# First context chunk rounded from PSUM, early splits reordered, key and value weight stores issued earlier

**Profile.** How to read it: one execution, slowest core, us unless ns; L and a number is a source line. 1 busy time by engine, 2 the same in 40 slices (tenths; PEclk the granted TensorE clock), 3 DMA queues, 4 the chain that set the end, 5 groups by cost and what they waited for, 6 DMA issues and landing times.

```text
span 879.4 us, 17390 instructions
## 1 busy us (share of the span) xinstructions
PE 846.4 (96%) x6331; PEld 787.1 (90%) x6331; DVE 574.4 (65%) x1530; ACT 440.6 (50%) x1023; POOL 348.7 (40%) x362
## 2 busy tenths in 40 slices
PE   3999999999999999999999999999999999998997
PEld 2989999999999999999999999999977689887885
DVE  7355556566586878755575665777777657656885
ACT  4565554645546465544545545445525424434552
POOL 5623624645353574646355344313301310003442
PEclk9999999999999999999999999999999999999999
DMA  7356336465566767766675664797577767932310
GB/s 220 130 174 202 112 136 222 162 212 212 203 241 229 258 221 238 249 214 216 231 239 191 235 218 154 269 345 248 187 274 301 307 244 285 349 133 96 96 49 25
DMA packets 71109, 183.04 MB, mean 208 GB/s; under 512 B 6336, under 2 KB 19568, under 8 KB 65008
## 3 DMA queue, kind: packets, MB, share of 16 engines
q1 hardware_dynamic: 70928, 181.90, 58.4%
q10 hardware_dynamic: 96, 0.02, 0.0%
HBM read 130.00 MB, written 50.86 MB: 206 GB/s over the span
## 4 chain that ended last, share of the span: by engine, by line
PE 77%; DVE 8%; DMA 6%; issue 4%; ACT 3%; POOL 1%; SPq 0%; DVEq 0%; ACTq 0%; POOLq 0%
PE pJ L1656 14%; PE pJ L1657 13%; PE pJ L1658 13%; PE pV L1786 7%; PE pS L1764 3%; PE pT L1772 3%; PE pS L1772 3%; PE pS L1656 2%; PE pT L1764 2%; PE pS L1657 2%; PE pS L1658 2%; DMA w_split<-wkst 2%; PE pX L1687 1%; PE pV L1656 1%; DMA WS<-w_split 1%
## 5 line engine op out<-in xcount | busy, mean ns | idle before, releaser
L1656 PE MATMUL pJ<-WV,XT 128*128 128x256 f32 x544 | 158.6, 292 | 0.1
L1657 PE MATMUL pJ<-WV,XT 128*128 128x256 f32 x544 | 153.8, 283 | 0.0
L1658 PE MATMUL pJ<-WV,XT 128*128 128x256 f32 x544 | 153.7, 283 | 0.0
L862 ACT ACTIVATE SP<-SP,xneg 128x768 f32<-128x768 f32 (+1 forms) x96 | 85.8, 896 | 120.7 <-DVE xneg L1239 120.7
L1656 PE MATMUL pJ<-XT,WK 128*128 128x384 f32 (+1 forms) x384 | 127.9, 333 | 6.4 <-issue 3.2
L1658 PE MATMUL pJ<-XT,WK 128*128 128x384 f32 (+1 forms) x384 | 125.9, 328 | 0.0
L1657 PE MATMUL pJ<-XT,WK 128*128 128x384 f32 (+1 forms) x384 | 125.9, 328 | 0.0
L1135 DVE TENSOR_TENSOR KT<-pJ,KT 128x384 fp32r<-128x384 f32 x96 | 51.0, 534 | 91.7 <-ACT KT L839 91.2
L1656 PEld LDWEIGHTS pJ<-WV,XT 128*128 128x128 f32 x544 | 104.1, 191 | 0.9 <-DVE KT L1135 0.4
L1657 PEld LDWEIGHTS pJ<-WV,XT 128*128 128x128 f32 x544 | 104.2, 192 | 0.0
L1658 PEld LDWEIGHTS pJ<-WV,XT 128*128 128x128 f32 x544 | 104.0, 191 | 0.0
(11 more groups left out here) (381 smaller groups left out, 2154.1 us busy)
## 6 DMA issues: line engine op xcount, KB each, us to landing
WS<-w_split SPq DMA_DIRECT2D x14, 2048.0 KB, 8.2
WV<-wv_split SPq DMA_DIRECT2D x20, 1024.0 KB, 7.5
WK<-wk_split SPq DMA_DIRECT2D x40, 512.0 KB, 4.4
w_split<-wkst SPq DMA_DIRECT2D x40, 512.0 KB, 3.5
w_split<-wvst SPq DMA_DIRECT2D x40, 512.0 KB, 4.0
XA<-w_split SPq DMA_DIRECT2D x4, 2048.0 KB, 13.0
xraw<-in_ctx SPq DMA_DIRECT2D x7, 768.0 KB, 6.3
wk_split<-WK SPq DMA_DIRECT2D x8, 512.0 KB, 4.1
```

The source lines that it names most:

```text
L862: ac.activation(SP[:, I % 2, h, 0:w], SP[:, I % 2, h, 0:w], ACT.Exp, bias=xneg[:, I % 2, h:h + 1], scale=XSC, accum_out=total).then_inc(c_ ...
L1656: te.matmul(dst, a(HI), b(HI), start=start, stop=False)
L1657: te.matmul(dst, a(HI), b(LO), start=False, stop=False)
L1658: return te.matmul(dst, a(LO), b(HI), start=False, stop=stop)
```

**Timings so far.**

- median of 3 runs: 880.55 us (879.76 to 883.33)
- profiled execution, its own time: 881.18 us
- its span: 879.4 us
- TensorE (PE) matmul busy: 846.4 us, 96%
- VectorE (DVE) busy: 574.4 us, 65%
- ScalarE (ACT) busy: 440.6 us, 50%
- GpSimd (POOL) busy: 348.7 us, 40%
- chain that ended last: PE 77%, DVE 8%, DMA 6%, issue 4%, ACT 3%
- TensorE busy, from 0 to 15.1 us: 4.46 us
- TensorE busy, from 40 to 60 us: 18.29 us

**Reference program.**

```python
x = x + xattn(ctx_1024, layernorm(x), mask, g1, b1, g2, b2, Wq, Wkv, Wout)
x = x + attn(layernorm(x), qw, kw, vw, ow)
x = x + ffn(layernorm(x), ...)

def xattn(x, latents, mask, g1, b1, g2, b2, Wq, Wkv, Wout):   # 16 heads of 64
    xn = layer_norm(x, g1, b1)                     # (2, 2048, 512)
    ln_lat = layer_norm(latents, g2, b2)           # (2, 128, 512)
    q = ln_lat @ Wq                                # inner size 1024
    kv = concatenate([xn, ln_lat], axis=1) @ Wkv
    k, v = split(kv, 2, axis=-1)
    weight = softmax(where(mask, q k^T / 8, -max)) # per head
    out = weight v
    return out @ Wout
```

**Modification.**

- `first_chunk` writes both the unrounded tile and its high part from PSUM with one `tensor_scalar` each, where a `tensor_copy` had rounded it from SBUF; it is called for k = 0, 1 and for k = 2, 3 apart, with `nmr` between them.
- The normalization of chunk 0 is a `scalar_tensor_tensor` in place of a `tensor_scalar`.
- GpSimd's `rsqrt` of chunk 1 comes ahead of the low part of key weights 0.
- ScalarE's early list is reordered; the splits of key and query weights 2 come last.
- TensorE turns latent 3 ahead of chunk 0, does three filling matmuls (`occupy`) ahead of queries 0, has the turns of k = 2, 3 in the middle of queries 0, and starts keys 0 when k = 0, 1 are split, with two filling matmuls and the wait for the rest in the middle.
- SyncE issues the stores of key weights 0 and 1 and value weights 0 among the loads, where they had stood behind all of them.

```diff
--- before.py
+++ after.py
@@ -500,8 +500,11 @@
             load_chunk(2)
             load_wq(2)
             load_wk(2)
+            keep_wk(0)
             load_wv(1)
+            keep_wv(0)
             load_wq(3)
+            keep_wk(1)
             load_wv(2)
             sp.dma_start(rope[:, 0, :], rope_cos).then_inc(d_rope, 16)
             sp.dma_start(rope[:, 1, :], rope_sin).then_inc(d_rope, 16)
@@ -516,9 +519,6 @@
                     load_piece(2 * j)
                     load_piece(2 * j + 1)
                 if I == 0:
-                    keep_wk(0)
-                    keep_wv(0)
-                    keep_wk(1)
                     load_wk(3)
                 if I + 2 < PAIRS:
                     keep_wk(I + 2)
@@ -675,9 +675,9 @@
             for k in range(KD):
                 pool.wait_ge(c_lh, k + 1)
                 gp.tensor_tensor(XL[:, LO, k, :], xtmp[:, k % 2, 0:T2], XL[:, HI, k, :].bitcast(F32), ALU.subtract).then_inc(c_ll, 1)
+            rsqrt(rstd, mv, 3, c_stat, 2, c_rstd)
             pool.wait_ge(c_wkh, 1)
             gp.tensor_tensor(WK[:, 0, LO], wkst[:, 0], WK[:, 0, HI].bitcast(F32), ALU.subtract).then_inc(c_w0, 1)
-            rsqrt(rstd, mv, 3, c_stat, 2, c_rstd)
             wq_lo(1)
             wk_lo(1)
             for k in range(KD):
@@ -913,19 +913,19 @@
                     last = ac.activation(dst, pL[k % 2][:, 0:T2], ACT.Identity, bias=vec[:, Kb2 + k:Kb2 + k + 1],
                                          scale=vec[:, Kg2 + k:Kg2 + k + 1])
                 last.then_inc(c_lh, 1)
-            wv_hi(0)
             act.wait_ge(c_lh, KD)
             ac.activation(XT[:, 0, HI, :, 0:P], XL[:, HI, :, 0:L].bitcast(F32), ACT.Copy)
-            wq_hi(1)
             act.wait_ge(c_ll, KD)
             ac.activation(XT[:, 0, LO, :, 0:P], XL[:, LO, :, 0:L].bitcast(F32), ACT.Copy).then_inc(c_lat0, 1)
-            wk_hi(1)
-            query_hi(0)
+            wv_hi(0)
             act.wait_ge(c_rstd, 2)
             act.wait_ge(s_nmr, 1)
             for t in range(3):
                 last = ac.activation(xraw1[:, t, :], xraw1[:, t, :], ACT.Identity, bias=nmr[:, t:t + 1], scale=rstd[:, t:t + 1])
             last.then_inc(c_norm1, 1)
+            query_hi(0)
+            wq_hi(1)
+            wk_hi(1)
             key_hi(0, 0)
             x_hi(1, 0)
             x_hi(1, 1)
@@ -936,13 +936,13 @@
             query_hi(1)
             key_hi(1, 0)
             key_hi(0, 1)
-            wk_hi(2)
-            wq_hi(2)
             value_hi(0, 1)
             exps(0, 0)
             exps(0, 1)
             value_hi(0, 2)
             key_hi(1, 1)
+            wk_hi(2)
+            wq_hi(2)
 
             for I in range(ITERS):
                 n, step, G = I + 1, steps_of(I), I // 2 + 1
@@ -1148,21 +1148,17 @@
                     last = ve.bn_aggr(mv[:, t, :], st[:, t, :])
                 last.then_inc(c_stat, 1)
 
-            def first_chunk():
-
-                for half_ in range(2):
-                    ks = (2 * half_, 2 * half_ + 1)
-                    for k in ks:
-                        dve.wait_ge(c_xt, k + 1)
-                        last = ve.tensor_scalar(xtmp0[k], pT[:, k % 2, 0:256], vec[:, Kg1 + k:Kg1 + k + 1],
+            def first_chunk(ks):
+
+                for k in ks:
+                    dve.wait_ge(c_xt, k + 1)
+                    for dst in (xtmp0[k], XT[:, 0, HI, k, P:CWID]):
+                        last = ve.tensor_scalar(dst, pT[:, k % 2, 0:256], vec[:, Kg1 + k:Kg1 + k + 1],
                                                 vec[:, Kb1 + k:Kb1 + k + 1], ALU.mult, ALU.add)
-                        last.then_inc(c_x0, 1)
-                    dve.wait_ge(c_x0, ks[1] + 1)
-                    for k in ks:
-                        last = ve.tensor_copy(XT[:, 0, HI, k, P:CWID], xtmp0[k])
-                    link(last)
-                    for k in ks:
-                        low(XT[:, 0, LO, k, P:CWID], xtmp0[k], XT[:, 0, HI, k, P:CWID]).then_inc(c_x0l, 1)
+                    last.then_inc(c_x0, 1)
+                dve.wait_ge(c_x0, ks[1] + 1)
+                for k in ks:
+                    low(XT[:, 0, LO, k, P:CWID], xtmp0[k], XT[:, 0, HI, k, P:CWID]).then_inc(c_x0l, 1)
 
             def lat_stats(src):
                 for b in range(B):
@@ -1313,7 +1309,8 @@
             lat_normal().then_inc(c_latn, 1)
             dve.wait_ge(c_rstd, 1)
             for t in range(2):
-                last = ve.tensor_scalar(xraw[:, t, :], xraw[:, t, :], mv[:, t, 0:1], rstd[:, t:t + 1], ALU.subtract, ALU.mult)
+                last = ve.scalar_tensor_tensor(xraw[:, t, :], xraw[:, t, :], mv[:, t, 0:1], rstd[:, t:t + 1].broadcast_to([P, D]),
+                                               ALU.subtract, ALU.mult)
             last.then_inc(c_norm0, 1)
             dve.wait_ge(d_raw1, 16)
             for t in range(3):
@@ -1324,9 +1321,10 @@
                 last = ve.bn_aggr(mv[:, t, :], st[:, t, :])
             last.then_inc(c_stat, 1)
             dve.wait_ge(s_vec, 1)
-            first_chunk()
+            first_chunk((0, 1))
             dve.wait_ge(c_rstd, 2)
             ve.scalar_tensor_tensor(nmr[:, 0:3], mv[:, 0:3, 0], -1.0, rstd[:, 0:3], ALU.mult, ALU.mult).then_inc(s_nmr, 1)
+            first_chunk((2, 3))
             dve.wait_ge(c_wvh, 1)
             low(WV[:, 0, LO], wvst[:, :, :], WV[:, 0, HI]).then_inc(c_wv0, 1)
             query_lo(0)
@@ -1661,6 +1659,11 @@
             pe.wait_ge(s_ident, 2)
             te.transpose(pX[:, 0:48], vrow[:, :], ident[0:48, 0:48]).then_inc(s_vt, 1)
             pe.wait_ge(s_vec, 1)
+            def occupy(bank, weights, moving, n):
+
+                for _ in range(n):
+                    te.matmul(bank, weights, moving, start=True, stop=True)
+
             def x_turn(C, k):
                 e = 4 * C + k - 4
                 bank, src = pX, xraw
@@ -1687,6 +1690,8 @@
                     last = te.transpose(bank[:, P * t:P * t + P], src[:, t, P * k:P * k + P], ident[:, :])
                 last.then_inc(c_xt, 1)
 
+            first_q = WQs[:, 0, HI, :, :].rearrange("p k n -> p (k n)")
+
             def job_bank(name):
                 j = job[name]
                 if j >= 2:
@@ -1709,6 +1714,9 @@
                 else:
                     pe.wait_ge(c_wql, p)
                 for k in range(KD):
+                    if p == 0 and k == 2:
+                        x_turn(0, 2)
+                        x_turn(0, 3)
                     last = product(bank[:, 0:T2], lambda s: WQs[:, p % 2, s, k, :], lambda s: XL[:, s, k, :], k == 0, k == KD - 1)
                 last.then_inc(c_j, 1)
 
@@ -1721,9 +1729,15 @@
                     pe.wait_ge(c_wkl, n)
                 elif q == 0:
                     pe.wait_ge(c_w0, 2)
-                if n % PAIRS == 0:
+                if n == 0 and q == 0:
+                    pe.wait_ge(c_lat0, 1)
+                    pe.wait_ge(c_x0l, 2)
+                elif n % PAIRS == 0:
                     x_ready(C)
                 for k in range(KD):
+                    if n == 0 and q == 0 and k == 2:
+                        occupy(pS[:, 0, :], WQs[:, 0, HI, 0, :], first_q, 2)
+                        pe.wait_ge(c_x0l, KD)
                     last = product(bank[:, 0:w], lambda s: WK[:, n % 2, s, k, :], lambda s: XT[:, C % 4, s, k, 0:w], k == 0, k == KD - 1)
                 last.then_inc(c_j, 1)
 
@@ -1817,11 +1831,11 @@
             latent(0)
             latent(1)
             latent(2)
+            latent(3)
             x_turn(0, 0)
             x_turn(0, 1)
-            latent(3)
-            x_turn(0, 2)
-            x_turn(0, 3)
+            pe.wait_ge(c_wqh, 1)
+            occupy(pS[:, 0, :], WQs[:, 0, HI, 0, :], first_q, 3)
             queries(0)
             project_keys(0, 0)
             x_turn(1, 0)
@@ -1893,11 +1907,6 @@
                     rows(pJ[:, 0, :], OT, 0, 1, 4, False, True).then_inc(s_y, 1)
                 if I + 2 < PAIRS:
                     queries(I + 2)
-
-            def occupy(bank, weights, moving, n):
-
-                for _ in range(n):
-                    te.matmul(bank, weights, moving, start=True, stop=True)
 
             def turn_rows(src, b, ready, count):
```

**Predicted.** TensorE, hardly idle from about 50 us, was taken as the bound. The head's 4.5 us and the store wait's 1.6 us make 6.1 us, less 0.3 us for new waits: 874.8 us predicted, range 871.5 to 878.5 us.

**Outcome.** Run time went down by 0.76%.

The changed kernel takes 874.10 us (median of 7, 872.08 to 875.84) against 880.55 us before (7 runs, 879.08 to 883.42): a ratio of 0.9924, 95% interval 0.9909 to 0.994, or about 6.5 us less. Its profiled execution took 874.96 us, with a span of 873.2 us against 879.4 us.

What follows compares the result with a forecast made beforehand.

Steps and rivals of the forecast that it cites:

- What is saved in the head reaches the end: Whole kernel: TensorE hardly idles from about 50 us, so time saved in the head should reach the end almost whole.
- The head gives 4.5 us: Kernel's head: the first key product should end near 21 us in place of 25.50 us, gaining 4.5 us.
- Half of the key product was no longer to wait for the last column groups: First key product on TensorE: its first halves no longer wait for chunk 0's last tiles; no size of its own given.
- Rounding straight from PSUM: VectorE, chunk 0: four casts go, four PSUM passes of about 0.5 us come, about 2 us less on VectorE.
- The normalization in another form: VectorE, chunk 0: the 2.36 us normalization, stretched beside GpSimd, should lose about 1 us.
- The filling matmuls were to bring the higher clock sooner: TensorE's head: five fillers and the earlier start should raise the clock sooner; fillers cost 1 to 2 us, mostly idle time.
- The wait for the store costs 1.6 us: ScalarE waits 5.33 us before the third key weights; early stores and a later split should save TensorE about 1.6 us.

**Why the prediction was right.**

The forecast was 874.8 us, and 874.1 us was measured. The main cause is that TensorE, which has next to no slack from about 50 us on, gets through its first 50 us sooner. Its start of the third query product moved from 60.23 to 53.30 us, 6.93 us, by three parts. The first key product is split into halves, which is worth about 2.3 us. The last part of context chunk 0 is ready 0.9 us sooner. And ScalarE's wait for a store is gone, which is worth about 2.7 us. The rest is that TensorE's matmuls and transposes in the head run at the higher clock sooner, part of which the split itself brings about; the parts overlap and were not all taken singly.

- **What is saved in the head reaches the end.** This held: 6.93 us at 60 us, 6.5 us in the medians.
- **The head gives 4.5 us.** The forecast was that the first key product would end near 21 us in place of 25.50 us. It ended at 21.70 us, 3.80 us sooner. At the first value product the gain was 4.31 us (26.42 to 22.11 us), as the transposes between the two ran at the higher clock as well. The parts were told less well than their sum:
  - Half of the key product was no longer to wait for the last column groups. This held, and is the largest part of the head; the forecast gave it no size of its own. With the product again in one piece, and no filling matmuls, the kernel took 876.53 us, and the first value product started 2.26 us later than in the kernel without the filling matmuls alone. It works twice. Half is done when the last column group comes. And TensorE has its clock at 2.4 GHz for the rest, after little idle time, where the product in one piece ran nearly all at 1.2 GHz. With the split start (and `nmr` made earlier) put alone into the kernel before, 1.80 to 2.00 us were gained (879.02 us); there TensorE still idled 2.17 us between the halves, and its clock fell.
  - Rounding straight from PSUM was to take about 2 us off VectorE. This failed. With the casts put back alone the kernel took 874.35 us, and the key product's second half started at 20.18 us, where the changed kernel had 20.38 us. The long cast rows of the kernel before (2.12 us for two) were for the most part no cost of a cast: two took 0.50 us with GpSimd idle. The rest of them was a wait for GpSimd. The last column group still came about 0.9 us sooner (21.22 to 20.33 us). VectorE started chunk 0 later (14.15 against 13.73 us), and the gain lies in its second pair of column groups, 2.69 us in place of 3.94 us. In the traces this goes with GpSimd's 3.93 us of idle time beside that pair, which the new order on ScalarE makes; no run tried that order by itself. The Trainium skill's page "SBUF — State Buffer", section "SBUF: two separate sides", says that VectorE and GpSimd share one port pair, and that it is given to one of them for a whole instruction where VectorE runs in a two-port mode or reads two inputs from SBUF. The trace agrees, with 0.76 us for a pair of subtractions with GpSimd idle and 1.58 to 1.85 us beside GpSimd's subtraction of 128x512.
  - The normalization in another form was to become about 1 us shorter. This failed: it took 2.89 us where it had taken 2.36 us, still beside GpSimd's subtractions. In the traces of the other runs the new form took 2.42 to 2.92 us and the old one 2.50 us, so no trace shows a gain of that size.
  - The filling matmuls were to bring the higher clock sooner. This was true and worth nothing: they moved the rise from near 19.8 to near 15.5 us, and without them the kernel took 873.83 us. The key product's second half started at 20.38 us either way, because VectorE set that.
- **The wait for the store costs 1.6 us.** The mechanism was right and the size too small: with the stores late and the split of the third key weights back in its old place the kernel took 877.30 us, and TensorE's third query product came 2.73 us later, beyond what its head had lost. The term counted TensorE's one idle time (1.62 us) and left out what follows it: about 1 us more in the key product and the transposes behind the stall, in part because ScalarE's exponentials came 4.35 us late. With the stores late but the split in its new place there was no wait (875.08 us, third query product at 53.18 us). So the early stores, which the prediction named first, are not needed beside the new order.

That the sum came out right is in part luck, as errors met. The forecast counted on 3 us from the casts and the normalization, and neither gave anything. In their place stood 0.9 us on VectorE, which goes with an idle GpSimd that the forecast had not named, a split start that had no size of its own, and 1.1 us more from the store's wait.

**What to carry to other kernels.**

A row of VectorE that is much longer than the same operation elsewhere in the trace may be a wait for GpSimd; look at what GpSimd runs in the same stretch before the operation is replaced, and try first to move that. A product over several column groups can start on those that are there; here that also left TensorE less idle time, and its clock was at the higher level for the rest. Before filling matmuls are put in to raise TensorE's clock, look for what ends its next wait: where another engine did, as here, the slow matmuls cost nothing.

**What the runs showed of the hardware.**

- The same operation of VectorE on three columns (`nmr`, a `scalar_tensor_tensor`) takes 0.15 us or 1.24 us. In the kernel with the split start alone it started at 17.69 us beside GpSimd's subtraction of 128x512 (17.63 us, 1.27 us long) and ended with it; in the changed kernel it followed GpSimd's and took 0.15 us. Not every row of GpSimd does this: in the kernel before, a pair of subtractions took 0.76 us (from 16.61 us) beside GpSimd's operation on three columns (from 16.74 us, 1.03 us long).
- TensorE's clock can fall in a short rest. In the kernel with the split start alone its matmuls of 384 columns started 0.17 us apart (2.4 GHz) before an idle time of 2.17 us and 0.32 us apart (1.2 GHz) after it. After idle times of 0.56 and 0.84 us in the changed kernel it was still up. The Trainium skill's page "TensorE: Matmul & The Clock Gate", section "Part 1: The HAM clock gate (the "warmup" mystery)", says that a gate sets one of these two rates by how busy TensorE has been; the fall behind the idle time of 2.17 us agrees.
- The clock column of the profile did not show the lower level. This window of the kernel before has 1.00 in that column, and its matmuls of 384 columns start 0.32 us apart, which is 1.2 GHz at one column in a cycle:

```profile
21.20:25.20 4.00, 3.87 (x12) 3.90 (x13) 2.03 (x6) 2.23 (x3) 0.00 (x0) 1.00 0.37 114
```
